# Tridiagonalization by reflectors: the sign's operands ahead of the products with the pairs, length and reflector on ScalarE, one scaled column on GpSimd, and a sum over the pairs in two parts

## The diff under test

In the steps of two to four tiles the product that picks alpha (`pick`) is issued before the products with the pairs (`bank[1]`) and no longer after them; the sum that gives the squared length is issued between the column's last two row products where three or four tiles are left. The squares and the reflector `v_col` move from VectorE to ScalarE, and ScalarE now waits at the head of each step for the pair of the step before. `v_low` moves to GpSimd. VectorE takes the sign and one half of the pairs' products ahead of the reciprocal, sums each half by itself, and makes `RR` before the column QX. The unread matmuls are narrower with four and three tiles, and those at the end of a two-tile step are gone.

```diff
         MORE = 1
 
 
-        FILL_T = ((512,), (512,), (512,), (512,))
-        FILL_END = ((), (), (256,), (320,))
+        FILL_T = ((256,), (320,), (512,), (512,))
+        FILL_END = ((), (), (), (320,))
         ROWS = 2
 
         def slot(k, *shape):
...
         lrow = slot(2, 2, N)[0:2 * NBLK]
         prod = slot(3, 4 * T * NBLK)
         rowsum, nudge = (slot(4, 2 * P)[:, P * k:P * (k + 1)] for k in range(2))
+        squares = slot(4, SLOT)[:, 3 * N:3 * N + T]
         FIRST = (T - ROWS + 1) * P - 1
         diag, DH = (slot(4, 3 * N)[:, N * k:N * (k + 1)] for k in (1, 2))
         pick, cols, rows, square, dots, early = bank[0], bank[2], bank[3], bank[3], bank[4], bank[5]
...
 
             return pick[:, 0:2 * (1 + k)].rearrange("p (c k) -> p c k", c=2)
 
-        def wide(moving):
+        def wide(moving, most=P):
 
             shape = list(moving.shape)[1:]
-            r = P // (shape[0] * (shape[1] if len(shape) == 2 else 1))
+            r = min(most, P // (shape[0] * (shape[1] if len(shape) == 2 else 1)))
             return moving.unsqueeze(1).to_broadcast([P, r, *shape]), r
 
         def matmul_wide(e, out, weights, moving, **kw):
...
                 h = slice(ph, T)
                 e.wait_ge(h_a, n)
                 e.tensor_tensor(a_low[:, h], PW[:, h, 0, 0], below[:, h, n], ALU.mult).then_inc(h_am, 1)
+                if k == 0:
+                    e.wait_ge(h_keep, 1 + blk)
+                e.wait_ge(h_rec, n)
+                if by_rows(ph):
+                    e.wait_ge(h_am, 2 * n - 1)
+                    e.tensor_scalar(v_low[:, h], a_low[:, h], RN, RC, ALU.mult, ALU.mult).then_inc(h_am, 1)
+                    e.wait_ge(h_qs, 2 * n)
+                else:
+                    e.wait_ge(h_qs, 2 * n - 1)
+                e.tensor_scalar(PW[:, h, 0, 1 + k], v_col[:, h], RC, None, ALU.mult).then_inc(h_v, 1)
+                e.tensor_copy(cT[:, j:n], RC)
                 if n < NH:
 
                     e.wait_ge(h_q, n)
                     nx = slice((n + 1) // P, T)
                     e.tensor_copy(PW[:, nx, 1, 0], eye[:, nx, n + 1]).then_inc(h_e, 1)
-                if k == 0:
-                    e.wait_ge(h_keep, 1 + blk)
                 if n == NH - NH % NBLK:
                     e.memset(PW[:, T - 1, :, NBLK], 0.0)
-                e.wait_ge(h_rec, n)
-                e.tensor_copy(cT[:, j:n], RC)
-                if not by_rows(ph):
-                    e.wait_ge(h_qs, 2 * n - FIRST - 1)
-                e.tensor_scalar(PW[:, h, 0, 1 + k], v_col[:, h], RC, None, ALU.mult).then_inc(h_v, 1)
                 e.wait_ge(h_w, n)
                 e.wait_ge(h_v, n)
                 e.tensor_tensor(MD, PW[:, ph, 0, 1 + k:2 + k], PW[:, ph, 1, 1 + k:2 + k], ALU.mult).then_inc(h_d, 1)
...
 
             return n - 1 - n // NBLK
 
-        def turned(n):
-
-            return inner(n) - inner(FIRST)
+        def parts(n):
+
+            return 2 * inner(n) if n <= FIRST else inner(FIRST) + inner(n)
 
         def house_scalar(e):
             for j, n, ph, k, par, last, blk in steps():
+                if n > 1:
+                    e.wait_ge(h_v, j)
+                    e.wait_ge(h_w, j)
                 if by_rows(ph):
+                    e.wait_ge(h_a, n)
+                    e.activation(squares[:, ph:T], PW[:, ph:T, 0, 0], ACT.Square, accum_out=AC).then_inc(h_sq, 1)
+                    e.activation(v_col[:, ph:T], PW[:, ph:T, 0, 0], ACT.Copy)
+                    e.wait_ge(h_dot, n)
+                    e.activation(ROOT, early[:, 0:1], ACT.Sqrt, bias=tiny[:, :]).then_inc(h_root, 1)
                     e.wait_ge(h_rows, n)
                     e.activation(rowsum, rows[:, 0:P], ACT.Copy).then_inc(h_qs, 1)
-                e.wait_ge(h_dot, n)
-                aa = early[:, 0:1] if by_rows(ph) else square[:, 0:1]
-                e.activation(ROOT, aa, ACT.Sqrt, bias=tiny[:, :]).then_inc(h_root, 1)
-                if not by_rows(ph):
-                    if n > FIRST + 1:
-                        e.wait_ge(h_v, j)
+                    e.wait_ge(h_nb, n)
+                    e.activation(v_col[:, ph:ph + 1], eye[:, ph, n:n + 1], ACT.Identity, scale=nEp[:, n:n + 1],
+                                 bias=PW[:, ph, 0, 0:1]).then_inc(h_qs, 1)
+                else:
+                    e.wait_ge(h_dot, n)
+                    e.activation(ROOT, square[:, 0:1], ACT.Sqrt, bias=tiny[:, :]).then_inc(h_root, 1)
                     e.wait_ge(h_nb, n)
                     e.activation(v_col[:, ph:T], eye[:, ph:T, n], ACT.Identity, scale=nEp[:, n:n + 1],
                                  bias=PW[:, ph, 0, 0:1]).then_inc(h_qs, 1)
...
                         for g in live:
                             mm = e.matmul(rows[32 * (g - ph):32 * (g - ph) + 32, 0:P], PW[:, kt, 0, 0:1].to_broadcast([P, 32]),
                                           X[:, kt, g * P:(g + 1) * P], start=(kt == ph), stop=(kt == T - 1))
+                        if kt == max(T - 2, ph + 1) and kt < T - 1:
+                            e.wait_ge(h_sq, n)
+                            matmul_wide(e, early, ones[:, :], AC, start=True, stop=True).then_inc(h_dot, 1)
                     mm.then_inc(h_rows, 1)
-                    e.wait_ge(h_sq, n)
-                    matmul_wide(e, early, ones[:, :], AC, start=True, stop=True).then_inc(h_dot, 1)
+                    if ph + 2 >= T:
+                        e.wait_ge(h_sq, n)
+                        matmul_wide(e, early, ones[:, :], AC, start=True, stop=True).then_inc(h_dot, 1)
                     if k:
                         e.wait_ge(h_w, j)
                         e.wait_ge(h_v, j)
-                        for t in live:
-                            matmul_wide(e, bank[1], a_of(t), PW[:, t, :, 0:1 + k], start=(t == ph), stop=(t == T - 1))
                     matmul_wide(e, pick, eye[:, ph, n:n + 1].to_broadcast([P, P]), PW[:, ph, :, 0:1 + k],
                                 start=True, stop=True).then_inc(h_al, 1)
-                    x_n, r = wide(X[:, ph:T, n])
+                    if k:
+                        for t in live:
+                            mm = matmul_wide(e, bank[1], a_of(t), PW[:, t, :, 0:1 + k], start=(t == ph), stop=(t == T - 1))
+                        mm.then_inc(h_t, 1)
+                    x_n, r = wide(X[:, ph:T, n], P // 2)
                     e.matmul(many[:, 1, 0:r, ph:T], ident[:, :], x_n, start=True, stop=True)
-                    e.wait_ge(h_qs, n)
-                    firsts, r = wide(ident[:, :].rearrange("p (t c) -> p t c", t=T)[:, 0:T - ph, 0])
+                    e.wait_ge(h_qs, 2 * n - 1)
+                    firsts, r = wide(ident[:, :].rearrange("p (t c) -> p t c", t=T)[:, 0:T - ph, 0], P // 2)
                     e.matmul(many[:, 0, 0:r, ph:T], rowsum, firsts, start=True, stop=True).then_inc(h_q, 1)
                 else:
                     for t in live:
...
                 keep_warm(e, FILL_T[ph])
 
                 e.wait_ge(h_p, n)
-                if not by_rows(ph):
-                    e.wait_ge(h_qs, 2 * n - FIRST - 1)
+                e.wait_ge(h_qs, 2 * n if by_rows(ph) else 2 * n - 1)
                 for t in live:
                     mm = matmul_wide(e, dots, v_col[:, t:t + 1].to_broadcast([P, P]), QX[:, par, t, 0:2],
                                      start=(t == ph), stop=(t == T - 1))
...
             e.wait_ge(s_X0, 10)
             e.wait_ge(h_keep, 1)
             e.tensor_copy(PW[:, :, 0, 0], x_low[:, :]).then_inc(h_a, 1)
-            def lengths(e, n):
-
-                h = slice(n // P, T)
-                if by_rows(n // P):
-                    e.wait_ge(h_a, n)
-                    e.scalar_tensor_tensor(out=v_low[:, h], in0=PW[:, h, 0, 0], scalar=1.0, in1=PW[:, h, 0, 0], op0=ALU.mult,
-                                           op1=ALU.mult, accum_out=AC).then_inc(h_sq, 1)
-
             def sign(e, n, alpha):
                 e.wait_ge(h_al, n)
                 e.tensor_scalar(SGN, alpha, 0.0, -0.5, ALU.is_lt, ALU.add).then_inc(h_sgn, 1)
...
                 e.wait_ge(h_sgn, 2 * n)
                 e.scalar_tensor_tensor(out=NB, in0=OFF, scalar=3.0, in1=HALF, op0=ALU.subtract, op1=ALU.mult).then_inc(h_nb, 1)
 
-            def reflector(e, n, h, NB):
-                e.wait_ge(h_nb, n)
-                e.scalar_tensor_tensor(out=v_col[:, h], in0=eye[:, h, n], scalar=NB, in1=PW[:, h, 0, 0], op0=ALU.mult, op1=ALU.add)
-
             def scales(e, n, alpha, NB):
                 e.wait_ge(h_nb, n)
                 e.tensor_scalar(NG[:, 1, n:n + 1], alpha, NB, NB, ALU.add, ALU.mult).then_inc(h_den, 1)
 
             def lows(e, n, h):
-                e.wait_ge(h_am, n)
+                e.wait_ge(h_am, FIRST + n)
                 e.wait_ge(h_rec, n)
                 e.tensor_scalar(v_low[:, h], a_low[:, h], RN, RC, ALU.mult, ALU.mult).then_inc(h_low, 1)
 
...
                 e.wait_ge(h_den, n)
                 e.reciprocal(RR, NG[:, :, n]).then_inc(h_rec, 1)
 
-            lengths(e, 1)
```

(55 more changed lines are left out.)

## The computation

```python
def _L2_gnn_ref(features, A, W1, b1, W2, b2):
    deg = jnp.sum(A, axis=0) + jnp.sum(A, axis=1) - jnp.diagonal(A)
    d_inv_sqrt = jnp.where(deg > 0, jax.lax.rsqrt(deg), 0.0)
    L = jnp.diag(deg) - A
    L_norm = d_inv_sqrt[:, None] * L * d_inv_sqrt[None, :]
    _, U = jnp.linalg.eigh(L_norm)
    agg = jnp.einsum('mn,bnd->bmd', U.T, features)
    h = jax.nn.relu(agg @ W1 + b1)
    out = h @ W2 + b2
    return jnp.einsum('nm,bmd->bnd', U, out)
```

## Where the time went without the edit

| what | before |
| --- | --- |
| median of 3 runs | 5779.17 us (5778.05 to 5780.2) |
| profiled execution, its own time | 5774.28 us |
| span of its trace | 5772.6 us |
| mean granted TensorE clock | 0.864 of full speed |
| busy: TensorE matmul, VectorE, ScalarE, GpSimd | 68%, 68%, 17%, 12% |
| steps at 900 us (four tiles, k about 30) | 6.60 us apart |
| steps at 1500 us (three tiles, k about 12) | 5.11 us apart |
| steps at 2100 us (two tiles, k about 25) | 4.74 us apart |
| VectorE, idle before the reciprocal of line 386, 700 to 2750 us | 376.1 us, released by ScalarE's root (line 252) |
| VectorE, idle before the sign of line 383, same stretch | 58.8 us, of it 52.7 released by TensorE |

### One profiled run, no edit

The page is one execution under the profiler, slowest core; times in us unless marked ns, Lnnn a source line. Parts: engine busy times, 40 slices in busy tenths (PEclk is TensorE's granted clock), DMA queues, the critical chain, the costliest instruction groups (busy, mean ns, idle before and its releaser), DMA issues. The chain is left out here.

```text
span 5772.6 us, 89756 instructions
## 1 busy us (share of the span) xinstructions
PE 3923.1 (68%) x26262; PEld 2485.3 (43%) x26262; DVE 3944.8 (68%) x22022; ACT 962.8 (17%) x2425; POOL 692.4 (12%) x3141
## 2 busy tenths in 40 slices
PE   6378898888888888888899899800000004778887
PEld 2166676656555555555544444400000003444444
DVE  3555555566666666666689999999998894235545
ACT  1110000001101111122222122100000000116555
POOL 0012121222222222233300000000000000000000
PEclk9689999999999999999999999955555556988887
DMA  1000000000000000000000000000000000000000
GB/s 38 29 4 1 2 2 1 2 1 1 1 1 1 1 1 1 1 1 1 1 1 1 1 1 1 1 1 1 1 0 1 1 7 0 3 2 8 5 7 10
DMA packets 30011, 20.92 MB, mean 4 GB/s; under 512 B 2672, under 2 KB 28784, under 8 KB 29552
## 3 DMA queue, kind: packets, MB, share of 16 engines
q1 hardware_dynamic: 29552, 15.80, 0.9%
HBM read 11.61 MB, written 4.19 MB: 3 GB/s over the span
## 5 line engine op out<-in xcount | busy, mean ns | idle before, releaser
L1825 PE MATMUL bank<-stats,ones 128*128 128x1 f32 x2 | 0.6, 348 | 1053.3 <-DVE stats L1153 1053.3
L273 PE MATMUL bank<-below,ones 128*128 128x512 f32 (+2 forms) x1530 | 689.9, 532 | 0.0
L200 PEld LDWEIGHTS bank<-QX,v_col 128*128 128x128 f32 x2550 | 322.1, 188 | 662.4 <-DVE QX L466 662.4
L200 PE MATMUL bank<-QX,v_col 128*128 128x128 f32 x2550 | 419.5, 294 | 241.7 <-DVE QX L466 239.7
L855 PE MATMUL bank<-junk,fm 128*128 128x512 f32 x1024 | 460.3, 592 | 0.0
L1825 PEld LDWEIGHTS bank<-stats,ones 128*128 128x128 f32 x2 | 0.5, 313 | 1053.5 <-issue 1053.5
L200 PE MATMUL bank<-PW 128*128 128x128 f32 (+13 forms) x2978 | 425.0, 277 | 0.0
L249 ACT ACTIVATE arena<-bank 128x128 f32<-128x128 f32 x383 | 106.3, 278 | 1809.9 <-PE bank L287 1809.9
L287 PE MATMUL bank<-X,PW 128*32 128x128 f32 x7392 | 329.6, 278 | 111.4 <-DVE PW L484 98.1
L386 DVE RECIPROCAL sc<-bank 128x1 f32<-128x1 f32 x510 | 84.7, 166 | 466.4 <-ACT sc L252 466.4
L200 PEld LDWEIGHTS bank<-PW 128*128 128x128 f32 x2978 | 372.8, 190 | 42.5 <-DVE PW L484 41.8
(11 more groups left out here) (434 smaller groups left out, 8483.9 us busy)
## 6 DMA issues: line engine op xcount, KB each, us to landing
xs<-in_x SPq DMA_DIRECT2D x32, 256.0 KB, 3.0
out_dram<-arena SPq DMA_DIRECT2D x16, 256.0 KB, 2.3
adj<-in_adj SPq DMA_DIRECT2D x1, 1024.0 KB, 5.8
junk<-in_level_masks SPq DMA_DIRECT2D x1, 896.0 KB, 4.5
arena<-in_L_gnn_alpha_train SPq DMA_DIRECT2D x1, 256.0 KB, 2.7
arena<-in_L_gnn_b SPq DMA_DIRECT2D x4, 64.0 KB, 5.6
arena<-in_L_gnn_W SPq DMA_DIRECT2D x1, 192.0 KB, 2.3
w1raw<-in_L_gnn_W SPq DMA_DIRECT2D x1, 128.0 KB, 5.1
```

Of the source, the lines that this page charges most:

```text
L200: return e.matmul(o, weights, m, **kw)
L273: e.matmul(bank[7][:, 0:width], ones[:, :], below[:, 0, 0:width], start=True, stop=True)
```

## Measured

Slower: a run takes 2.5% more time than it did.

| | before | changed |
| --- | --- | --- |
| median | 5779.68 us (4 runs) | 5923.26 us (4 runs, 5919.61 to 5938.88) |
| ratio to before | 1 | 1.0253 (95%: 1.0233 to 1.0273) |
| span of the trace | 5772.6 us | 5917.8 us |
| four-tile steps: from the end of step 1 to the end of step 127 | 799.6 us | 822.3 us (+22.7) |
| three-tile steps, to the end of step 255 | 709.0 us | 788.2 us (+79.3) |

A step's end is taken as the start of the instruction that writes the new column (line 484 before, 494 now). All of the loss is in the steps that the change rewrote. The spans of the steps are those of one profiled execution of each kernel. Parts of the page of the changed kernel: busy time by engine, granted clock in 40 slices, and the group of the sign.

What follows compares the result with a forecast made beforehand. It took 383 steps to be bound by how long after a column is ready VectorE hands QX to TensorE. 128 x 0.18 + 128 x 0.14 - 127 x 0.15 = 22 us slower: 5801 us, range 5730 to 5850.

Steps and rivals of the forecast that it cites:

- The longer chain: VectorE, sign to QX, three tiles: reciprocal, excess, norm, both sums and second product in series, about 1.95 us against 1.31.
- how much earlier the sign would come: Three-tile steps: loads for the pairs leave the sign's path, gaining perhaps 0.45 us, not 0.75, since TensorE stalls.
- Four tiles: Four-tile steps: the larger load taken from the pick's way, 0.97 us, pays; about 0.15 us a step faster.
- Two tiles: Two-tile steps: less is taken out of the pick's way, the longer chain costs about 0.14 us a step.
- no earlier than today: Squared length's load: ScalarE's square may start only when line 488 has ended, so it comes no earlier than before.
- The other side: Length slips between row products without a stall; four-tile steps gain 0.4 us, others break even, near 5728 us; faster: chance 0.30.
- The clock: TensorE: the narrower unread matmuls are on no path, and the granted clock was expected to hold.

## Afterwards

### Why the prediction had the direction and missed the size

- **Main cause, shown.** The kernel became 143.6 us slower because more of VectorE's work now stands, one instruction after another, between the sign of alpha and QX, the column that TensorE waits for: about 0.7 us more in each of 383 steps, while the sign itself came only 0.14 to 0.56 us earlier. With the reciprocal and the excess (the instructions that need the squared length and its root) put back ahead of the sign the kernel took 5834.7 us, with the sum over the pairs in one part 5844.9, with both 5789.3, so 134 of the 143.6 us hang on VectorE's order and its split sum. VectorE's instructions start in the order of the program, so the reciprocal stood behind a sign that was still waiting for TensorE: in three-tile steps it started at 2.58 us after the column, and at 1.87 as soon as it was issued first. The Trainium skill, on the page "DVE: scalar operands, raw-bit mode, write accounting and state across instructions" (section 5, "Flops that outlive an instruction"), calls VectorE's queue one in-order queue; these starts agree. With two tiles only 12.5 of the 50.3 us lost came back with both undone, since there the root comes later than the sign's operand and a reciprocal put first holds the sign back (2.33 us after the column, not 1.79); the late length, below, costs more there.
- **The longer chain was foreseen, at nearly its size.** The prediction put the way from sign to QX at 1.95 us in a three-tile step, 0.64 more than before; it was 1.96 in that step, and 0.70 to 0.71 more as the median of each kind. That step had four open pairs, and not some twelve as the page before has it; with the larger k of most steps the way took 1.53 us before and 2.23 after, and the growth is nearly the same.
- **The step that failed: how much earlier the sign would come.** The prediction took the 0.75 us of loads for the pairs out of the sign's path with three tiles, gave 0.30 us back for TensorE's stall in front of its last row products and the pick, and so counted on 0.45 us. The sign came 0.14 us earlier: the stall and the row products' loads took back 0.61 us. The sum for the length now stands between two groups of row products. The row products' 32-column loads began 0.12 us behind the end of the length's full-width ones, the pick's full-width loads 0.20 us behind the end of those; with 0.30 us for the length's own loads and 0.15 for the row products' the pick's load comes 0.77 us after the length's with three tiles, where it was 0.89 before. With two tiles, where the row products are not split, it is 0.21. The Trainium skill's page "TensorEngine Tiling (Array Packing)", section "Key Properties", says that a change of tiling mode drains TensorE; these gaps fit that, though the trace shows no drain as such. No run put the row products back in one piece, so their share is read from the trace and not from an experiment.
- **Four tiles, forecast 0.15 us a step faster, were 0.19 slower.** The sign came 0.56 us earlier, but the chain behind it took 0.71 more; the forecast needed the sign some 0.8 us earlier. **Two tiles, forecast 0.14 slower, were 0.42 slower:** the sign gained 0.34 us, where the forecast needed some 0.5, and here too 0.71 were lost.
- **The length "no earlier than today" was right for three tiles and too kind for two.** ScalarE's square waited for the pair of the step before, started 0.70 us after the column in a three-tile step, and its sum had to be read by an instruction of its own (0.19 us). With two tiles the length's load went from 0.85 to 1.05 us after the column; with four it came 0.22 us earlier (1.29 to 1.08, medians), as it no longer stands behind the last row products. With the squares alone put back on VectorE the kernel took 5862.3 us, 60.9 less.
- **The range.** By the median steps 128 x 0.60 + 128 x 0.42 + 127 x 0.19 = 155 us, near the 152.8 us by which the steps' spans grew in the trace. The forecast of 22 us had the same terms, with the sign's gain too large by about 0.31 us with three tiles, 0.16 with two and 0.24 with four (91 us in all), the chain too short by some 0.07 us a step (25 us), and the 0.03 us behind QX left out (12 us). All three err to the same side, and the range of 5730 to 5850 us left no room for that. The direction was right since the longer chain outweighs the sign's gain, as forecast; with four tiles alone it was forecast the wrong way.
- **The other side did not come.** The case named for a faster kernel was a length that slips in between the row products without a stall. TensorE had the stall all the same: even with the squares early again, the pick's load stood 0.77 us behind the length's.
- **The clock held nearly.** The kernel before with only the narrower unread matmuls took 5780.8 us, within 0.1% of its own time. In the changed kernel the stretches at 1.2 GHz cost some 10 of the 152.8 us, an estimate from how much longer the steps that overlap them are than their neighbours.
- **What stays of the change pays.** With VectorE's order and the squares put back, and TensorE's order, the reflector on ScalarE, the scaled column on GpSimd and the narrower unread matmuls kept, the kernel took 5732.9 us, 0.75% under the kernel before. Which of them brings this was not tried, and neither was the 0.03 us by which the way from QX to the next column grew.

### What to carry to other kernels

When an operand is brought forward, look at what the engine that receives it must still do behind it: here reciprocal and excess had run in the wait for the operand, and one sum behind it became two; together that cost more than the earlier operand gave. On an engine that starts its instructions in order, issue first what becomes ready first: with three and four tiles that was the reciprocal, and issuing it first won 63 and 40 us; with two it was the sign, and the same order lost 16. In these traces a change between 32-column and full-width loads left TensorE's loading idle for 0.12 or 0.20 us, and two full-width products in a row left none, so a small full-width matmul is better put next to its like than between 32-column ones.

### What was unexpected of the hardware

- The matmul of 128 x 128 for the length between two groups of 32-column products made length and pick 0.77 us apart instead of 0.21, with 0.15 us of other loads between them (the loads of the 6 row matmuls with three tiles).
- On ScalarE, the square of 3 elements with a sum took 0.21 us and the reading of the sum 0.19 us more; on VectorE the same took 0.16 and 0.08 us. A column that is scaled by two operands took 0.35 us on GpSimd and 0.31 on VectorE, and no instruction waited for it on GpSimd.
- TensorE was granted 1.2 GHz for 58.0 us of the 510 steps in the changed kernel, whose steps wait longer and whose unread matmuls are narrower (27.3 with the narrower matmuls alone, 10.2 before); the medians by step hardly depend on it.
